# A vision tower's attention: the background part of a group issued between its second and third unit of scores

**Profile.** One profiled execution on the slowest core, in us unless ns is written; L12 is line 12 of the kernel. 1 busy time (PEld: TensorE's weight loads), 2 busy tenths in 40 slices (PEclk: granted clock), 3 DMA queues, 4 the chain that ended last, 5 costly groups with the idle time before them and its releaser, 6 DMA issues.

```text
span 5003.3 us, 120613 instructions
## 1 busy us (share of the span) xinstructions
PE 4700.4 (94%) x42756; PEld 2303.2 (46%) x42756; DVE 1180.1 (24%) x2985; ACT 4615.3 (92%) x5018; POOL 61.4 (1%) x76
## 2 busy tenths in 40 slices
PE   3899999999999999999999999999999999999994
PEld 3444444444444444444444444444444444444442
DVE  7113102332023310234111430124202332000114
ACT  0899999999999999999999999999999999999992
POOL 0000000000000000000000000000000000000000
PEclk7999999999999999999999999999999999999996
DMA  4323331431333332442333332342331441333212
GB/s 140 61 64 81 67 49 42 109 94 33 64 64 102 80 54 41 91 101 53 66 53 94 86 65 46 65 102 75 60 62 42 118 86 28 64 57 76 35 30 69
DMA packets 133232, 346.37 MB, mean 69 GB/s; under 512 B 22093, under 2 KB 94232, under 8 KB 119320
## 3 DMA queue, kind: packets, MB, share of 16 engines
q1 hardware_dynamic: 132656, 338.44, 32.2%
HBM read 219.67 MB, written 118.68 MB: 68 GB/s over the span
## 4 chain that ended last, share of the span: by engine, by line
PE 72%; ACT 18%; issue 5%; DVE 3%; DMA 1%; ACTq 1%; SPq 0%; DVEq 0%
PE PO L1058 35%; PE S L1035 28%; ACT E L621 18%; PE PO L964 2%; PE PO L987 2%; PE PO L957 1%; PE PO L992 1%; PE PO L952 1%; PE PO L955 1%; PE PO L990 1%; ACTq L619 0%; DVE QB L746 0%; DVE XN L690 0%; DVE PARTS L761 0%; DVE QSH L755 0%
## 5 line engine op out<-in xcount | busy, mean ns | idle before, releaser
L621 ACT ACTIVATE E<-S 128x1008 f32<-128x1008 f32 x4992 | 4608.9, 1032 | 282.2 <-PE S L1035 249.7
L1058 PE MATMUL PO<-E,VX 128*32 128x393 f32 (+4 forms) x27136 | 2485.2, 484 | 12.8 <-issue 10.1
L1035 PE MATMUL S<-QA,KA 50*128 50x504 f32 (+27 forms) x13120 | 1961.0, 388 | 151.6 <-ACT E L621 80.6
L1035 PEld LDWEIGHTS S<-QA,KA 50*128 50x128 f32 x13120 | 1223.4, 183 | 897.5 <-ACT E L621 618.9
L1058 PEld LDWEIGHTS PO<-E,VX 128*32 128x32 f32 x27136 | 763.9, 108 | 1060.9 <-issue 468.0
L861 DVE COPY OB<-PO 128x393 f32<-128x393 f32 x128 | 72.3, 565 | 891.6 <-PE PO L1058 889.0
L964 PE MATMUL PO<-XNT,WQK 128*128 128x224 f32 x448 | 149.9, 425 | 31.4 <-DVE QB L746 30.8
L707 DVE COPY H<-PO 128x512 f32<-128x512 f32 (+1 forms) x56 | 35.5, 634 | 525.3 <-PE PO L952 524.9
L854 DVE SCALAR_TENSOR_TENSOR VRES<-PO,gcol,VRES 128x512 f32<-128x512 f32 (+1 forms) x56 | 38.6, 693 | 488.2 <-PE PO L992 487.9
L822 DVE TENSOR_TENSOR VRES<-PO,H 128x512 f32<-128x512 f32 (+1 forms) x56 | 35.4, 632 | 485.2 <-PE PO L987 485.1
L732 DVE TENSOR_TENSOR VRES<-PO,BV 128x512 f32<-128x512 f32 (+1 forms) x56 | 35.4, 634 | 481.0 <-PE PO L957 481.0
(11 more groups left out here) (80 smaller groups left out, 1144.3 us busy)
## 6 DMA issues: line engine op xcount, KB each, us to landing
QA<-qk_scratch SPq DMA_DIRECT2D x384, 196.1 KB
KA<-qk_scratch SPq DMA_DIRECT2D x384, 196.1 KB
qk_scratch<-PARTS SPq DMA_DIRECT2D x96, 448.0 KB, 3.0
o_scratch<-OB SPq DMA_DIRECT2D x128, 196.5 KB, 2.0
v_scratch<-VRES SPq DMA_DIRECT2D x32, 400.0 KB, 2.7
VH<-v_scratch SPq DMA_DIRECT2D x64, 200.0 KB, 3.2
DX<-r_scratch SPq DMA_DIRECT2D x48, 196.5 KB
XN<-o_scratch SPq DMA_DIRECT2D x48, 196.5 KB
```

The source lines that it names most:

```text
L621: nc.scalar.activation(E[:, at:at + UW].rearrange("p (n w) -> p n w", w=BW), S[u % SLOTS][:, :, 0:BW], ACT.Exp, scale=SCALE).then_inc(prob ...
L1035: last = nc.tensor.matmul(S[u % SLOTS][0:r, n, at:at + w], KA[par][rows_, kt * P:kt * P + r].bitcast(F32R), QA[par][rows_, q0:q0 + w].bitc ...
L1058: last = nc.tensor.matmul(PO[half][32 * j:32 * j + 32, to:to + c1 - c0], VX[par][0:r, kt, :], E[0:r, c0 % EW:c0 % EW + c1 - c0], start=kt ...
```

**Timings so far.**

- median of 3 runs: 5010.64 us (5007.18 to 5011.85)
- profiled execution: its time / its span: 5005.1 us / 5003.3 us
- TensorE (PE) busy: 4700.4 us, 94%
- ScalarE (ACT) busy: 4615.3 us, 92%
- VectorE (DVE) busy: 1180.1 us, 24%
- ScalarE idle, released by a unit's scores: 249.7 us in 365 waits, the longest 128.2 us
- weight loads of scores, idle until ScalarE: 618.9 us in 1349 waits
- chain that ended last: PE 72%, ACT 18%, issue 5%, DVE 3%

**Computes.**

```python
h = concat([cls_tok, cls, patches @ W.T + b])              # (8, 3138, 128)
qkv = layernorm(h) @ Wqkv.T + bqkv
q, k = rope(q), rope(k)
attn = softmax(q @ k.T * 16 ** -0.5)                       # 8 images x 8 heads, 3138 x 3138
h = h + (attn @ v) @ Wproj.T + bproj
x = layernorm(h)
scores = softmax(mean(x, axis=1) @ Wg + bg); idx = argmax(scores)
return h + scores[idx] * (x @ We[idx] + be[idx])
```

**Patch.** In every group but the head's last, the background part is issued behind the group's second unit of scores and ahead of its third, where it stood behind the strips' products. In the last group of a head it stays where it was.

```diff
                     for i in range(GPH):
                         if i < GPH - 1:
                             for u in range(SLOTS * i + SLOTS, SLOTS * i + 2 * SLOTS):
+                                if u % SLOTS == SLOTS - 1:
+                                    background(i)
                                 qk(b, h, u)
...
                         for k in GROUP_STRIPS[i]:
                             pv(b, h, k)
...
-                        background(i)
+                        if i == GPH - 1:
+                            background(i)
                     background_over(0)
```

**Predicted.** TensorE, almost tied with ScalarE, was taken to set the pace in groups with a background part, without idle time. Splitting the scores would add 0.08 us in 1064 groups, 85 us in all, giving 5090 us, range 4940 to 5180.

**After the run.** New time over old: 1.0122, so slower.

The changed kernel took 5073.44 us (median of 4 runs, 5063.39 to 5074.98), the kernel before 5010.55 us in its 4 runs of that measurement: a ratio of 1.0122, 95% interval 1.0106 to 1.0138, or 62.9 us more. The profiled execution has a span of 5072.2 us at a granted clock of 0.977, against 5003.3 us at 0.98 before.

What follows compares the result with a forecast made beforehand.

Steps and rivals of the forecast that it cites:

- TensorE has no idle time to put the part into: In groups with a background part, TensorE sets the pace and has no idle time; what it does in order must add up.
- a chain whose pieces add up to the group's length: Embedding group: strips' products 1.46 us, embedding part 0.30 and three units of scores 1.05, together 2.81 us.
- the rival: TensorE's wait for the third unit's slot is idle; filling it saves 0.10 us a group, about 4900 us; faster: chance 0.24.
- ScalarE's small wait ahead of a group's first unit: Query or key groups: ScalarE's 0.18 us wait for the next group's first unit goes once the part leaves that path.
- the cost of a split: Scores split into two units and one: 0.05 to 0.15 us a group, 0.08 in the middle; 85 us over 1064 groups.
- counted all parts alike: About 152 of 156 parts per image move, in seven of eight turns: 1064 groups, each charged 0.08 us.
- the head ends stay as they are: Head ends, with their long waits, were expected not to change.

**Why the prediction was right, and where its sizes were off.**

The prediction was 5090 us, slower by some 80 us: TensorE has no idle time to put the part into, and scores that are split cost more. The change made the kernel slower by 62.9 us, 5010.55 to 5073.44. A group is here what TensorE does for three units of scores: the scores, the background part, and the products of one or two finished strips with the values.

**The main cause: the change splits the three units of scores into two runs, and in TensorE's sequence two runs cost more than one.** In a group with a query or key part the three units took 0.96 us together; split around the part they take 0.68 + 0.43 = 1.11 us, while the part (0.57 us) and the strips' products (1.48 us) stay as they were, and the group goes from 3.01 to 3.16 us. With the part as early but behind the third unit, so that the scores stay together, the kernel took 5015.08 us, ratio 1.0011: of 62.9 us some 5 are left. With the part between the first and the second unit, the split elsewhere, it took 5053.73 us, and the scores 0.44 + 0.66 us. The third unit does not come too late for ScalarE: the three exponentials of a group take 2.82 us before and after. What makes the second run dear is the part between: with 128 rows it adds to the group's length, with 51 rows it did not (below).

**Right for most groups: TensorE has no idle time there to put the part into.** The prediction read this from a chain whose pieces add up to the group's length. After the change they still add up without a gap: 0.68 + 0.57 + 0.43 + 1.48 = 3.16 us, the measured length. The prediction's rival, that TensorE waits for the third unit's slot and the part fills this wait, would have given about 4900 us.

**Wrong for some groups: there the rival held.** Where a group has the products of one strip in place of two, TensorE did wait for ScalarE ahead of the third unit. One such wait of the kernel before:

```profile
1580.26 0.51 PE L1035 MATMUL S<-QA,KA 50*128 50x504 f32 x3 [0.29 <-ACT E L621]
```

By the trace 90 of the 222 waits of the scores' products, 32.3 us, lie in groups with one strip and a part; in the changed kernel 7 such waits with 1.2 us are left, and all waits together fell from 80.6 to 40.5 us. With the part behind the third unit they stay, 79.2 us. So the part between the units does fill this wait. If each microsecond of it is one of the kernel, which is an estimate, the split cost about 103 us and 40 us of that came back.

**Not a wait: the idle time of the scores' weight loads.** It named ScalarE for 618.9 us before and 1003.9 us after, while the products waited less; with the part behind the third unit it was 1087.4 us in a kernel of 5015.08 us. A score's weight load that comes right behind the strips' products shows 0.64 us of idle time before it in the changed kernel and names ScalarE; in the kernel before, the part's load in the same position shows 0.64 us too, and names no engine:

```profile
1573.27 0.30 PEld L964 LDWEIGHTS PO<-XNT,WQK 128*128 128x128 f32 x2 [0.64 <-issue]
```

The changed kernel, the first scores behind the strips' products:

```profile
1586.55 0.41 PEld L1035 LDWEIGHTS S<-QA,KA 50*128 50x128 f32 x5 [0.64 <-ACT E L621]
```

An equal figure whatever comes next is more likely the strips' products running out than a wait for ScalarE. So this sum grows when scores in place of parts come behind the strips' products, and says little about the time.

**Wrong: that ScalarE's small wait ahead of a group's first unit goes.** It was 0.18 us in a query group and became about 0.35 us, and ScalarE's idle time until scores rose from 249.7 to 313.5 us, about as much as the kernel lost. Where TensorE sets the length of a group, taking a part out of the way to the next first unit only moves the wait; ScalarE's 2.82 us of work are done early either way.

**Off in size: the cost of a split, and the sum came near in part by luck.** The prediction took 0.08 us for each of 1064 groups, 85 us in all. For the kinds whose part fills 128 rows the median group got longer by 0.09 to 0.16 us, the mean one by 0.06 to 0.13 us, some 72 us over the counted groups. The rows it went by show no split: 0.61 + 0.49 = 1.10 us in the chain is one run of scores behind the part in TensorE's timeline, which the chain cuts where it finds 0.01 us of "issue", and both it and the 1.05 us beside it are of embedding groups:

```profile
1336.27 1.25 PE L1035 MATMUL S<-QA,KA 50*128 50x348 f32 x7
```

A query group's scores take 0.96 us from start to start when they stay together. That 85 us came out near 62.9 comes from two errors that offset each other in part: the cost of a split was taken too small, and what the filled waits and the embedding gave back was left out.

**Missed: the embedding parts gain.** The prediction counted all parts alike. The embedding's weights fill 51 rows, and between the units of scores, which fill 50 rows on either half of the array, its weights load while the scores still run: its groups went from 2.78 to 2.71 us. With the embedding parts moved alone the kernel took 5005.21 us (0.9988, 0.9979 to 0.9997); with all others moved alone 5077.80 us (1.0133). When the embedding was made to multiply 128 rows in place of 51, its moved groups took 3.02 us and its unmoved ones 2.88 us, so the gain of the move became a loss. The two moves' own -5.2 and +67.4 us make 62.2 of the measured 62.9. The gain has an end: 2.71 us is about what ScalarE needs for three units by itself (2.73 us by 29 units in 26.36 us). A stretch of embedding groups in ScalarE's timeline, the kernel before and then the changed one, 2.78 and 2.72 us for three units:

```profile
1334.16 69.43 ACT L621 ACTIVATE E<-S 128x1008 f32<-128x1008 f32 x75 [0.74 <-PE S L1035]
```

```profile
1354.11 65.27 ACT L621 ACTIVATE E<-S 128x1008 f32<-128x1008 f32 x72 [0.30 <-PE S L1035]
```

So these groups came down to ScalarE's pace, as the rival had said of all groups; the rows from which the prediction took that TensorE has no idle time (2.81 us) were of such a group.

**Not quite: that the head ends stay as they are.** At the start of one head TensorE waited 2.09 us for ScalarE before the change and 2.54 us after it, and the granted clock behind the wait was 0.56 over 3.5 us (1930 to 1933.5) and 0.51 over 10.5 us (1956 to 1966.5), near the lower of its two levels (1.2 of 2.4 GHz). The first scores behind that wait, before and after:

```profile
1929.68 1.15 PE L1035 MATMUL S<-QA,KA 50*128 50x116 f32 x8 [2.09 <-ACT E L621]
```

```profile
1956.38 1.74 PE L1035 MATMUL S<-QA,KA 50*128 50x116 f32 x8 [2.54 <-ACT E L621]
```

Over whole runs the granted clock goes with some 10 of the 62.9 us: the run of the changed kernel at 0.980 took 5063.39 us, the three at 0.976 to 0.977 took 5072.87 to 5074.98 us, and the kernel before, at 0.978 to 0.980, 5007.47 to 5013.79 us. What makes the wait at the head's start longer was not followed.

Left open: why the groups are 0.02 us shorter with the split behind the first unit than with that behind the second, and how much of the 5 us that remain with the part behind the third unit is its place.

**What to carry to other kernels.**

Before work is moved into an engine's wait, add up its pieces from start to start in the groups that hold that work: if the sum is the group's length, there is no wait to fill, whatever the idle times of the weight loads say. Do it for each sort of group, the lighter ones too, and look for waits on the rows of the products: the lighter groups may have a wait that the heavier ones have not. Keep short products of one kind together when the work between them uses the whole array; work that fills only one half of the rows can go between products on halves. A faster way to the next unit is worth nothing while another engine's sum sets the pace.

**What the runs showed of the hardware that was not expected.**

A run of scores has a cost that does not grow with its units: one unit takes 0.43 to 0.44 us, two take 0.66 to 0.68, three 0.91 to 0.96, so by these lengths, as an estimate, each further unit costs about 0.25 us and the run itself about 0.18 us. An added run around a part of 128 rows costs about that, 0.15 us.

Weights of 51 rows were loaded while products on 50-row halves were still running (0.34 us after the first of their loads). Weights of 128 rows in the same place came 0.68 us after, behind 0.27 us in which nothing was loaded. The Trainium skill's page "TensorE: Matmul & The Clock Gate", section "The mechanism" of its part on packing small matmuls, says that weight loads overlap with running products only when their groups of rows differ. For this part the trace agrees: in the same place it overlapped with 51 rows, which leave the rows of one half of the scores free, and did not with 128. For loads among products of one kind the trace does not agree. The strips' weights fill all 128 rows (32 columns each) and are loaded while the strips' products run, which fill the same rows; the changed kernel, a run of products and then two rows of its weight loads:

```profile
1588.23 1.55 PE L1058 MATMUL PO<-E,VX 128*32 128x393 f32 x18
...
1588.59 0.12 PEld L1058 LDWEIGHTS PO<-E,VX 128*32 128x32 f32 x3 [0.20 <-issue]
1588.92 0.28 PEld L1058 LDWEIGHTS PO<-E,VX 128*32 128x32 f32 x7 [0.21 <-issue]
```

So the rows alone do not decide it.
